# Adjacency attention: the large matmul products run from the last column to the first

### Which function is being tuned?

```python
h      = maximum(layernorm(x), 0)
query  = h @ Wq.T + bq;  keyt = h @ Wk.T + bk;  value = h @ Wv.T + bv
weight = adj * exp(query @ keyt.T)            # 1024 x 1024
weight = weight / sum(weight, axis=2)
out    = x + weight @ value
```

### What was edited?

In `product`, the destination and both moving operands are replaced by views that run from column 511 to column 0. Matmul column k then reads column 511-k of the moving operand and writes column 511-k of the bank, so every element of the result lands where it landed before. The stationary operands, the order of the instructions, the waits and all other engines' instructions are the same. Matmuls that don't go through `product` (the transposes, the weight product, the bias rows) are not touched.

```diff
             def product(out_ps, lhs_hi, lhs_lo, rhs_hi, rhs_lo, first, last):
 
+                out_ps, rhs_hi, rhs_lo = out_ps[:, ::-1], rhs_hi[:, ::-1], rhs_lo[:, ::-1]
                 pe.matmul(out_ps, lhs_hi, rhs_hi, start=first, stop=False)
                 pe.matmul(out_ps, lhs_hi, rhs_lo, start=False, stop=False)
                 return pe.matmul(out_ps, lhs_lo, rhs_hi, start=False, stop=last)
```

### What does the profiler show before the change?

One profiled execution on the slowest core, in us unless ns is written; L12 is line 12 of the kernel. 1 busy time (PEld: TensorE's weight loads), 2 busy tenths in 40 slices (PEclk: granted clock), 3 DMA queues, 4 the chain that ended last, 5 costly groups with the idle time before them and its releaser, 6 DMA issues.

```text
span 2122.3 us, 29216 instructions
## 1 busy us (share of the span) xinstructions
PE 2116.4 (100%) x9323; PEld 1750.0 (82%) x9323; DVE 1624.2 (77%) x3692; ACT 783.0 (37%) x1408; POOL 621.6 (29%) x400
## 2 busy tenths in 40 slices
PE   9999999999999999999999999999999999999999
PEld 7888888888888888888888888888888888888887
DVE  5777787876878867888777877778877787777855
ACT  5252332524334243342433424234242332523321
POOL 2330424304243141421404224042240423304222
PEclk9999999999999999999999999999999999999999
DMA  5323323233323324133332333323333323233211
GB/s 164 80 80 80 93 77 70 79 94 85 87 52 86 93 81 98 40 99 79 98 80 51 108 59 99 80 59 99 77 82 80 79 80 79 79 80 96 63 40 60
DMA packets 211420, 172.07 MB, mean 81 GB/s; under 512 B 7417, under 2 KB 200193, under 8 KB 203265
## 3 DMA queue, kind: packets, MB, share of 16 engines
q1 hardware_dynamic: 211168, 171.08, 31.7%
q10 hardware_dynamic: 160, 0.14, 0.0%
HBM read 137.63 MB, written 33.55 MB: 81 GB/s over the span
## 4 chain that ended last, share of the span: by engine, by line
PE 100%; DVE 0%; ACT 0%; issue 0%; DVEq 0%; POOL 0%; POOLq 0%
PE work L922 22%; PE work L924 22%; PE work L923 22%; PE o_ps L922 11%; PE o_ps L924 11%; PE o_ps L923 11%; PE o_ps L1055 1%; PE work L965 0%; PE work L1069 0%; DVE res L798 0%; PE work L1062 0%; PE o_ps L1034 0%; DVE v_lo L745 0%; ACT v_hi L454 0%; DVEq L72 0%
## 5 line engine op out<-in xcount | busy, mean ns | idle before, releaser
L834 DVE TENSOR_TENSOR prob<-e_sb,prob 128x512 f32<-128x512 f32 x256 | 223.5, 873 | 270.4 <-ACT e_sb L517 268.5
L922 PE MATMUL work<-hT_hi,uT_hi 128*128 128x512 f32 x1024 | 398.3, 389 | 0.0
L923 PE MATMUL work<-hT_lo,uT_hi 128*128 128x512 f32 x1024 | 398.3, 389 | 0.0
L924 PE MATMUL work<-hT_hi,uT_lo 128*128 128x512 f32 x1024 | 398.3, 389 | 0.0
L922 PE MATMUL o_ps<-v_hi,pT_hi 128*128 128x512 f32 x1024 | 398.3, 389 | 0.0
L923 PE MATMUL o_ps<-v_lo,pT_hi 128*128 128x512 f32 x1024 | 398.3, 389 | 0.0
L924 PE MATMUL o_ps<-v_hi,pT_lo 128*128 128x512 f32 x1024 | 398.3, 389 | 0.0
L374 POOL TENSOR_TENSOR prob_sum<-prob 128x512 f32<-128x512 f32 x32 | 41.6, 1300 | 1042.7 <-DVE prob L834 1042.7
L374 POOL TENSOR_TENSOR prob_sum<-prob_sum,prob 128x512 f32<-128x512 f32 x192 | 263.0, 1370 | 225.2 <-DVE prob L834 225.2
L517 ACT ACTIVATE e_sb<-work,s_col 128x512 f32<-128x512 f32 x256 | 175.7, 686 | 392.6 <-PE work L924 392.1
L767 DVE STREAM_TRANSPOSE prob<-adj_in 128x512 f32<-128x512 f32 x256 | 280.7, 1096 | 0.0
(11 more groups left out here) (102 smaller groups left out, 3017.5 us busy)
## 6 DMA issues: line engine op xcount, KB each, us to landing
adj_in<-in_adj_dram SPq DMA_DIRECT2D x256, 256.0 KB, 4.6
xn<-in_x_dram SPq DMA_DIRECT2D x128, 256.0 KB, 5.5
res<-in_x_dram SPq DMA_DIRECT2D x32, 1024.0 KB, 4.8
out_dram<-res SPq DMA_DIRECT2D x31, 1024.0 KB, 3.9
adj_in<-in_L_gnn_Wk_w_dram SPq DMA_DIRECT2D x4, 256.0 KB, 4.4
adj_in<-in_L_gnn_Wq_w_dram SPq DMA_DIRECT2D x4, 256.0 KB, 4.7
res<-in_L_gnn_Wv_w_dram SPq DMA_DIRECT2D x2, 512.0 KB, 7.4
out_dram<-res SPq DMA_DIRECT2D x3, 256.0 KB, 2.7
```

What stands on the lines that cost most here:

```text
L834: dve.tensor_tensor(prob[:, u % RING], e_sb[:, u % 2], prob[:, u % RING], ALU.mult).then_inc(prob_ready, 1)
L922: pe.matmul(out_ps, lhs_hi, rhs_hi, start=first, stop=False)
L923: pe.matmul(out_ps, lhs_hi, rhs_lo, start=False, stop=False)
L924: return pe.matmul(out_ps, lhs_lo, rhs_hi, start=False, stop=last)
```

### How fast was the old version?

| what | value |
|---|---|
| median of 3 runs | 2124.71 us (2124.22 to 2125.16) |
| the profiled execution's own time | 2124.05 us |
| its span in the trace | 2122.3 us |
| TensorE matmul busy (PE) | 2116.4 us, 100% of the span, 9323 matmuls |
| TensorE weight load busy (PEld) | 1750.0 us, 82% |
| VectorE busy (DVE) | 1624.2 us, 77% |
| ScalarE busy (ACT) | 783.0 us, 37% |
| GpSimd busy (POOL) | 621.6 us, 29% |
| granted TensorE clock, mean | 1.00 of full speed |
| DMA, mean over the span | 81 GB/s |

### Faster or slower?

The kernel now needs 2.9% more time.

| kernel | median | ratio to before, 95% interval | three matmuls of a product |
|---|---|---|---|
| before | 2124.83 us (4 runs) | | 0.680 us |
| after | 2185.61 us (4 runs) | 1.0287 [1.0269, 1.0304] | 0.700 us |

The change makes the kernel 60.8 us slower. The span of the profiled execution grew from 2122.3 to 2183.9 us, by 61.6 us.

The account below looks back on a forecast made before the run. TensorE was taken to bound the kernel from end to end: 9216 matmuls at 0.2267 us make 2089 us, plus some 34 us of head and tail, with the forecast unchanged at 2124.7 us, range 2119 to 4100 us.

Parts of the forecast that it names:

- What bounds the kernel: Whole kernel: TensorE bounds it from end to end, chain 100% PE, score matmuls idle 0.0 us; all 9216 changed matmuls on that path.
- a descending address costs nothing: Large matmuls' SBUF read and PSUM write: backward order leaves 0.227 us between starts and 2124.7 us; within 0.2% had 0.52.
- The rival: Operand read or PSUM write pairs neighbouring columns only ascending: 0.440 us a matmul, 4091 us; slower by over 0.2% had 0.44.
- The small fixed cost: Each of the large matmuls takes a fixed 10 ns more, giving 2217 us; no chance of its own.
- two outcomes: Whole kernel: either no change at 2124.7 us, or two cycles a column near 4091 us.
- The 13 ns: Large matmuls: about 13 ns above 0.2133 us for 512 columns, all that a faster time could come from; faster had 0.04.

### Why was the prediction wrong?

**The main cause.** TensorE takes about 6.7 ns longer for each of its 9216 large matmuls (0.2333 instead of 0.2267 us from start to start), because it reads the moving operand's groups of four columns (16 bytes in a partition) from the last to the first. With only the moving operand's read turned backwards, column by column, the kernel took 2185.26 us, against 2185.61 us for the whole change and 2124.83 us before it. With groups of four read from the last to the first but ascending inside it took 2185.79 us; with the groups ascending and only the four columns inside turned round it took 2124.62 us. With the two halves of 256 columns swapped, ascending inside each, it took 2124.40 us, so a single jump back costs nothing that can be measured. The weight loads are not seen to take part: their records are 188 ns long before and after, and in a kernel with 32 stationary columns, where they were 108 ns long, a descending matmul of 512 columns still took 0.2332 us. Whether the read goes by four columns or by larger groups, and why it is slower in descending order, no run shows.

**What bounds the kernel: right.** The prediction held that TensorE bounds it from end to end, so that any change in the distance between two matmul starts reaches the end in full. PE is 99% of the chain after the change. The distance went from 0.2267 to 0.2333 us, and 9216 times the difference is 61 us, where 60.8 us were measured.

**The step that failed: a descending address costs nothing.** The argument was that a backward step of one element the read and the write "still use every element of the same lines, in the other order", and so the likeliest time was 2124.7 us. For the write this holds: with the bank alone written backwards the kernel took 2124.17 us, ratio 0.9999 [0.9990, 1.0009]. For the read it fails: with the read alone backward the distance, which the prediction left at 0.227 us, became 0.2333 us. Only inside a group of four columns did the descending read cost nothing. That the same elements are used does not settle the time; the order in which they come counts too, and here it made 2.9%.

The Trainium skill, "Advanced Engine Details and Errata", Memory Cachelines, states that accesses which fall on the same 16-byte line of SBUF run at full performance. The unchanged time of the reversed groups of four (2124.62 us) agrees with this, taking each group as one such line.

**The rival: right in its direction, far off in size.** It had the read or the write handle neighbouring columns together only in ascending order, so that each column would take two cycles, the distance 0.440 us and the kernel 4091 us. The distance grew by 6.7 ns, not by 213 ns, and turning neighbouring columns round inside a group of four cost nothing, so that mechanism is refuted: 2124.62 us with the read so, 2124.17 us with the whole write backwards.

The Trainium skill, "PSUM — Partial Sum Buffer", Specifications, states that a non-contiguous access pattern slows matmuls significantly, and the prediction left open whether a backward step is one. A backward write shows no such slowing here: 0.2267 us from start to start with it, 0.2267 us without it.

**The small fixed cost: nearest in size.** The prediction named 10 ns a matmul and 2217 us as one more possibility, without a chance of its own or a mechanism. About two thirds of that came, 6.7 ns. Whether it is fixed for a matmul or grows with its columns is open. In the kernel with only 32 stationary columns, descending matmuls of 256 columns took 4.2 ns more than ascending ones (0.1177 against 0.1135 us), where a fixed cost asks for 6.7 ns and one in proportion to the columns for 3.3 ns. At 512 columns the difference there was 1.9 ns, but the ascending matmul had itself gone from 0.2267 to 0.2313 us.

**The range** of 2119 to 4100 us held the time only because it spanned two outcomes, neither of which came; its point, no change, missed by 60.9 us. The chances, 0.52 for no change and 0.44 for slower, leaned to the wrong side by little.

### What carries over to other kernels?

Where TensorE is never idle, let the moving operand run through SBUF upwards, at least from one group of four float32 to the next, as far as matmuls of 128x512 float32r show it; if an order has to be reversed, the PSUM side took it for free here. Read the distance between two matmul starts over a long run in one stage: multiplied by the count, it gave the change of the whole time within 1 us. When an access pattern changes on both sides of an instruction, turn each side alone before arguing about either.

### What did the runs show of the hardware that was not expected?

- A matmul of 128x512 float32r that reads its groups of four columns from the last to the first takes 0.2333 us from start to start, ascending 0.2267 us, at the same granted clock of 2.4 GHz. Swapping two ascending halves of 256 columns leaves 0.2267 us, so the cost is not one of a single jump back.
- Writing a PSUM bank from its last column to its first, with accumulation, takes the same 0.2267 us.
- The 13 ns that an ascending matmul takes above its 512 columns at 2.4 GHz (0.2267 against 0.2133 us) were not a fixed cost of a matmul: two ascending matmuls of 256 columns, with 32 stationary columns in place of 128, took 0.2270 us together, so each had about 7 ns above its columns. In the stage of the values of the same kernel a matmul of 512 columns took 0.2313 us, 18 ns above, though the record of a weight load was shorter there, 110 against 188 ns. No run here explains that stage.
